# Gated attention's lead-in: four tiles in a row, a quarter rounded earlier, the context split on GpSimd

### Which function is being tuned?

```python
def _div_clamp_fp8(x, scale):
    y = jnp.clip(x.astype(jnp.float32) / scale, -FP8_MAX, FP8_MAX)
    y = y.astype(jnp.bfloat16).astype(jnp.float32)
    return _fp8_roundtrip(y)
...
ln_out = _ln(hidden_states, ln_w, ln_b)
q = _fp8_linear_pertensor(ln_out, wq, wq_scale, q_in_scale).reshape(b, s, g, hpg, d)
q = _ln(q, qln_w, qln_b)
k = _fp8_linear_pertensor(ln_out, wk, wk_scale, k_in_scale).reshape(b, s, g, d)
k = _ln(k, kln_w, kln_b)
v = _fp8_linear_pertensor(ln_out, wv, wv_scale, v_in_scale).reshape(b, s, g, d)
core = _gqa(q, k, v).reshape(b, s, nh * d)
...
kvx = jnp.einsum('bsi,oi->bso', cond, w_kv_x)
```

### What was edited?

- The first unit's four tiles are projected one after another, tiles 2 and 3 into banks 4 to 7 (where the turned rows lay), and turned one after another.
- VectorE rounds the third quarter behind the second, ahead of step 0; before, in the midst of step 0.
- ScalarE takes the last quarter out of PSUM ahead of step 0 (into the tile pT) and scales its two halves between later pieces of step 0.
- The split of the context leaves ScalarE (high part) and VectorE (low part) at the end of step 0; GpSimd does it in pieces of 256 columns at the start.
- The sums, centring and splitting of the second set of weights move from steps 0 and 1 into step 1.

```diff
+        CTX_PIECES = TOKENS // 256
...
+        def tile_bank(h, i):
+            return (ROW_BANKS[0], ROW_BANKS[2])[i - 2] if h == 0 and i >= 2 else PROJ + 2 * (i % 2)
...
-                if n >= 2:
-
-                    pe.wait_ge(s["tk_copied"], n - 1)
+                if 2 <= n < 4:
+
+                    pe.wait_ge(s["affine_done"], 2 * CH * (n - 1))
+                if n >= 4:
+
+                    before = n - 2 if n >= 6 else n - 4
+                    pe.wait_ge(s["tk_copied"], before + 1)
                     if i % 2 == 0:
-                        pe.wait_ge(s["tq_copied"], n // 2)
+                        pe.wait_ge(s["tq_copied"], before // 2 + 1)
...
-            for h in range(UNITS):
+            for i in range(4):
+                project(0, i)
+            for i in range(4):
+                turn_tile(0, i)
+            for h in range(1, UNITS):
                 step(h)
...
+                if h == 1:
+                    for c in range(CH):
+                        weights_high(1, c)
...
-                if h == 0:
-                    weights_high(1, 0)
-                if h == 0:
-
-                    act.wait_ge(s["c_in"], 16)
-                    for c in range(CH):
-                        nc.scalar.copy(ctx_hi[:, c, :], ctx_in[:, c, :]).then_inc(s["c_high"], 1)
...
+            def first_step():
+                for i in range(4):
+                    squares(0, i)
+                    copy_values(0, i)
+                scale_rows(3, 0)
+                keys(0, 0)
+                keys(0, 1)
+                scale_rows(3, 1)
+                keys(0, 2)
+                keys(0, 3)
...
+            affine_rows(3)
+            first_step()
+            for h in range(1, UNITS):
                 step(h)
...
+            pieces = [(c, slice(256 * n, 256 * n + 256)) for c in range(CH) for n in range(CTX_PIECES)]
+            pool.wait_ge(s["c_in"], 16)
+            for c, cols in pieces:
+                nc.gpsimd.tensor_copy(ctx_hi[:, c, cols], ctx_in[:, c, cols]).then_inc(s["c_high"], 1)
+            for n, (c, cols) in enumerate(pieces):
+
+                pool.wait_ge(s["c_high"], n + 1)
+                nc.gpsimd.tensor_tensor(ctx_lo[:, c, cols], ctx_in[:, c, cols], ctx_hi[:, c, cols].bitcast(F32), ALU.subtract
+                                        ).then_inc(s["c_low"], 1)
...
-                if h == 0:
-
-                    quantise_rows(2)
                 if is_unit(h - 2):
                     quantise(h - 2, 1)
-                if ahead and h % 2 == 0:
+                if own and h % 2 == 0 or h == 1:
                     sum_weights(g + 1, 0)
+                if h == 1:
+                    centre_weights(1, 0)
...
+                if h == 1:
+                    sum_weights(1, 1)
+                    centre_weights(1, 1)
...
+                if h == 1:
+                    for c in range(CH):
+                        weights_low(1, c)
...
-                    for c in range(CH):
-
-                        dve.wait_ge(s["c_high"], c + 1)
-                        nc.vector.tensor_tensor(ctx_lo[:, c, :], ctx_in[:, c, :], ctx_hi[:, c, :].bitcast(F32), ALU.subtract
-                                                ).then_inc(s["c_low"], 1)
...
             quantise_rows(1)
+            quantise_rows(2)
 
             dve.wait_ge(s["acc_zeroed"], 1)
```

More of the change, by code:

```diff
@@ L219, in project @@
                 n, par = 4 * h + i, h // 2 % 2
-                first, tokens = PROJ + 2 * (i % 2), slice((4 * (h % 2) + i) * P, (4 * (h % 2) + i) * P + P)
+                first, tokens = tile_bank(h, i), slice((4 * (h % 2) + i) * P, (4 * (h % 2) + i) * P + P)
                 if i == 0 and h % 2 == 0:
@@ L226, in project @@
                     pe.wait_ge(s["quantised"], 2 * h + i // 2 + 1)
-                if n >= 2:
-                    pe.wait_ge(s["tk_copied"], n - 1)
+                if 2 <= n < 4:
[3 more added lines that the diff above has]
+                    pe.wait_ge(s["tk_copied"], before + 1)
                     if i % 2 == 0:
-                        pe.wait_ge(s["tq_copied"], n // 2)
+                        pe.wait_ge(s["tq_copied"], before // 2 + 1)
                 if n == 8:
-                    pe.wait_ge(s["c_low"], CH)
+                    pe.wait_ge(s["c_low"], CH * CTX_PIECES)
                 for bank, col, width, kind, wcol in PRODUCTS[par]:
@@ L248, in turn_tile @@
             def turn_tile(h, i):
-                n, bank = 4 * h + i, PROJ + 2 * (i % 2)
+                n, bank = 4 * h + i, tile_bank(h, i)
                 pe.wait_ge(s["normed"], n + 1)
@@ L418, in squares @@
                 for j in range(6):
-                    bank = PROJ + 2 * (i % 2) + j // 4
+                    bank = tile_bank(h, i) + j // 4
                     if j == 4:
@@ L430, in copy_values @@
                     act.wait_ge(s["pv_ready"], 4 * (h - 3) + 4)
-                nc.scalar.copy(v_rows[:, h % 3, i, :], ps[:, PROJ + 2 * (i % 2) + 1, 256:512]).then_inc(s["v_copied"], 1)
+                nc.scalar.copy(v_rows[:, h % 3, i, :], ps[:, tile_bank(h, i) + 1, 256:512]).then_inc(s["v_copied"], 1)
             def keys(h, i):
-                t, kind = 4 * (h % 2) + i, h // 2 % 2
+                t, kind, bank = 4 * (h % 2) + i, h // 2 % 2, tile_bank(h, i)
                 act.wait_ge(s["tk_ready"], 4 * h + i + 1)
@@ L438, in keys @@
                     nc.scalar.activation(qT[:, 2 * t:2 * t + 2].rearrange("p b h s -> p h b s"),
-                                         ps[:, PROJ + 2, :].rearrange("p (h b s) -> p h b s", h=2 * HPG, b=2),
+                                         ps[:, bank, :].rearrange("p (h b s) -> p h b s", h=2 * HPG, b=2),
                                          ACT.Identity, bias=vec[:, V_HLN + 2 * kind + 1:V_HLN + 2 * kind + 2],
                                          scale=vec[:, V_HLN + 2 * kind:V_HLN + 2 * kind + 1])
-                nc.scalar.activation(kT[:, :, t * P:t * P + P], ps[:, PROJ + 2 * (i % 2) + 1, 0:2 * P].rearrange("p (r n) -> p r n", r=2),
+                nc.scalar.activation(kT[:, :, t * P:t * P + P], ps[:, bank + 1, 0:2 * P].rearrange("p (r n) -> p r n", r=2),
                                      ACT.Identity, bias=vec[:, V_HLN + 5 + 2 * kind:V_HLN + 6 + 2 * kind],
@@ L463, in probs_out @@
                 act.wait_ge(s["pt_ready"], 2 * u + r + 1)
+                if 2 * u + r == 0:
+                    act.wait_ge(s["scaled"], 8 * 4)
                 if 2 * u + r > 0:
@@ L483, in step @@
                     take(h - 2, 1)
-                if h % 2 == 1 and g + 1 < GROUPS:
+                if h % 2 == 1 and 0 < g < GROUPS - 1:
                     weights_high(g + 1, 1)
@@ L487, in step @@
                     keys(h, 1)
-                if h == 0:
-                    scale_rows(3)
                 if here:
@@ L521, in _, with turned_rows, affine_rows, scale_rows @@
             act.wait_ge(s["params_ready"], 6)
-            def scale_rows(q):
+            def turned_rows(q):
+                return lnT if q < 3 else pT[:].rearrange("p q m -> p (q m)")
+            def affine_rows(q):
                 act.wait_ge(s["rows_turned"], q + 1)
-                if q > 0:
+                if 0 < q < 3:
                     act.wait_ge(s["scaled"], 8 * q)
                 for c in range(CH):
-                    nc.scalar.activation(lnT[:, c * 256:c * 256 + 256], ps[:, ROW_BANKS[q], c * 256:c * 256 + 256], ACT.Identity,
+                    nc.scalar.activation(turned_rows(q)[:, c * 256:c * 256 + 256], ps[:, ROW_BANKS[q], c * 256:c * 256 + 256], ACT.Identity,
                                          bias=vec[:, V_LNB + c:V_LNB + c + 1], scale=vec[:, V_LNW + c:V_LNW + c + 1]
                                          ).then_inc(s["affine_done"], 1)
-                if q >= 2:
+            def scale_rows(q, c):
+                if q >= 2 and c == 0:
                     act.wait_ge(s["quantised"], q - 1)
-                for c in range(CH):
[L535 to L538, removed]
+                act.wait_ge(s["affine_done"], CH * q + c + 1)
+                for t in range(4):
+                    nc.scalar.activation(scaled16[:, q % 2, c, t, :], turned_rows(q)[:, c * 256:c * 256 + 256], ACT.Copy,
+                                         scale=r_in[:, CH * t + c:CH * t + c + 1]).then_inc(s["scaled"], 1)
+            def first_step():
[8 more added lines that the diff above has]
+                keys(0, 3)
             def tail():
@@ L548, in tail @@
                 take(LAST, 1)
[L550 to L555, removed]
+            for q in range(3):
+                affine_rows(q)
+                for c in range(CH):
+                    scale_rows(q, c)
+                if q == 0:
+                    for c in range(CH):
+                        weights_high(0, c)
+            affine_rows(3)
+            first_step()
+            for h in range(1, UNITS):
                 step(h)
@@ L679, in queries @@
```

(16 more changed lines are left out.)

### What does the profiler show before the change?

How to read it: one execution, slowest core, us unless ns; L and a number is a source line. 1 busy time by engine, 2 the same in 40 slices (tenths; PEclk the granted TensorE clock), 3 DMA queues, 4 the chain that set the end, 5 groups by cost and what they waited for, 6 DMA issues and landing times. The chain is left out here.

```text
span 910.2 us, 16736 instructions
## 1 busy us (share of the span) xinstructions
PE 823.5 (90%) x6132; PEld 662.6 (73%) x6132; DVE 702.3 (77%) x1061; ACT 532.2 (58%) x1516; POOL 336.4 (37%) x477
## 2 busy tenths in 40 slices
PE   1588999999999999976999999998999997999997
PEld 1477888888888888863778888886655554888886
DVE  7897999999999998797564555557898895665643
ACT  5767877877788777723543333334677774333332
POOL 1234444444444444414333332212285543122410
PEclk9979999999999999989999999999999998999999
DMA  4101010101010100007223333221000001112001
GB/s 166 47 2 70 2 70 2 71 1 71 1 71 2 71 1 25 2 1 271 52 99 117 104 121 111 79 70 46 27 1 2 2 1 69 35 36 69 0 1 47
DMA packets 13707, 46.30 MB, mean 51 GB/s; under 512 B 1952, under 2 KB 5376, under 8 KB 11328
## 3 DMA queue, kind: packets, MB, share of 16 engines
q1 hardware_dynamic: 13488, 45.27, 14.6%
q10 hardware_dynamic: 144, 0.03, 0.0%
HBM read 44.12 MB, written 1.18 MB: 50 GB/s over the span
## 5 line engine op out<-in xcount | busy, mean ns | idle before, releaser
L423 ACT ACTIVATE square<-ps 128x128 bf16<-128x128 f32 x384 | 101.7, 302 | 7.6 <-PE ps L242 6.2
L1361 POOL TENSOR_TENSOR moe_w_lo<-moe_w_all,moe_w_hi 128x384 fp32r<-128x384 f32 x48 | 56.2, 1203 | 121.8 <-ACT moe_w_hi L1471 121.8
L242 PE MATMUL ps<-wt_hi,xq 128*128 128x512 f32 (+1 forms) x256 | 88.0, 362 | 10.7 <-DVE wt_lo L654 10.7
L579 POOL TENSOR_TENSOR rstd<-rstd,half_neg 128x6 f32<-128x6 f32 x64 | 93.4, 1459 | 5.0
L584 POOL TENSOR_TENSOR probs<-probs,total 128x512 f32<-128x512 f32 x32 | 44.7, 1398 | 127.2 <-DVE total L700 127.2
L423 ACT ACTIVATION_READ_ACCUMULATOR square<-ps 128x1 f32 x384 | 87.6, 233 | 0.0
L1980 ACT ACTIVATE ca_probs<-ps 128x512 f32<-128x512 f32 x128 | 69.5, 595 | 28.1 <-PE ps L1894 26.9
L1487 ACT CAST moe_in_hi<-moe_inner 128x512 fp32r<-128x512 f32 x48 | 29.8, 621 | 93.5 <-DVE moe_inner L1568 93.5
L242 PE MATMUL ps<-wt_lo,xq 128*128 128x512 f32 (+1 forms) x256 | 83.4, 347 | 0.0
L1400 PE MATMUL ps<-moe_hT_hi,moe_w_hi 128*128 128x512 f32 x192 | 75.8, 395 | 5.0 <-POOL moe_w_lo L1361 4.4
L2065 DVE TENSOR_REDUCE context_mx<-ps 128x4 f32<-128x1024 f32 x64 | 75.9, 1211 | 2.2 <-PE ps L1863 2.1
(11 more groups left out here) (240 smaller groups left out, 2405.9 us busy)
## 6 DMA issues: line engine op xcount, KB each, us to landing
moe_w_all<-in_experts SPq DMA_DIRECT2D x8, 1152.0 KB, 5.9
w_in<-in_wt SPq DMA_DIRECT2D x8, 1024.0 KB, 5.7
moe_shares<-route_rows SPq DMA_DIRECT2D x14, 384.0 KB, 3.7
wp_in<-in_wp SPq DMA_DIRECT2D x8, 512.0 KB, 3.5
moe_shares<-route_rows SPq DMA_DIRECT2D x14, 256.0 KB, 3.9
ffn_codes<-in_codes SPq DMA_DIRECT2D x8, 384.0 KB, 3.2
ffn_w_scales<-in_code_scales SPq DMA_DIRECT2D x8, 384.0 KB, 3.8
moe_shares<-route_rows SPq DMA_DIRECT2D x14, 128.0 KB, 3.6
```

Source lines behind the costliest of these rows:

```text
L242: last = mm(ps[:, first + bank, col:col + width], left[:, c, tokens], w[:, c, wcol:wcol + width], start=(j == 0), stop=(j == len(steps) - 1))
L423: last = nc.scalar.activation(square[:, i % 2, j, :], ps[:, bank, (j % 4) * P:(j % 4) * P + P], ACT.Square, scale=float(HD) ** -0.5, accum ...
L579: nc.gpsimd.tensor_tensor(rstd[:, i % 2, :], rstd[:, i % 2, :], k.half_neg[:, 0:6], ALU.pow).then_inc(s["rstd_ready"], 1)
L1361: last = nc.gpsimd.tensor_tensor(w_lo[:, b, cols], w_all[:, b, cols], w_hi[:, b, cols].bitcast(F32), ALU.subtract)
```

### What were the times without the change?

| | |
|---|---|
| median time of 3 runs | 910.57 us (910.3 to 912.99) |
| profiled execution, its own time | 912.29 us |
| its span in the profile | 910.2 us |
| TensorE busy | 823.5 us (90% of the span) |
| VectorE busy | 702.3 us (77%) |
| ScalarE busy | 532.2 us (58%) |
| GpSimd busy | 336.4 us (37%) |

### What was predicted before the run?

VectorE's in-order queue and its waits were taken to bind the lead-in. Step 1 starting 9.9 us earlier, less 2.5 for GpSimd's pieces and 1.2 for late low weights, gave 6.2 us net: 904.2 us, range 899.5 to 908.5.

### What happened to the run time?

Change in run time: +1.2%.

The changed kernel took 925.22 us (median of 6 runs, 916.65 to 926.72) against 910.75 us before (6 runs, 910.3 to 912.99): the ratio recorded over all runs is 1.0123, 95% interval 1.0094 to 1.0152 (the medians alone give 1.0159). Four of the six runs lie at 925.2 to 926.7 and two at 916.7 and 917.7. The profiled execution is one of the first group: 926.72 us, span 924.9.

The account below looks back on a forecast made before the run.

Parts of the forecast that it names:

- An earlier step 2 should carry through to the end: From step 2's first normalisation (81.00 us) VectorE is nearly without idle, so the forecast lead should last to the kernel's end.
- Third quarter rounded behind the second, the end at 36.4 us: Lead-in, VectorE: second rounding ends at 30.8 us, the third quarter's takes 5.6 more, with four tiles projected by then.
- 9.9: Lead-in: microseconds by which step 1 was to start earlier, before what GpSimd's pieces and the moved weight work give back.
- GpSimd's split beside VectorE's rounding costs 2.5 us: Lead-in: GpSimd's sixteen pieces run during the first roundings; three to four VectorE operations slowed, some 2.5 us in all.
- the estimate of 0.8: Lead-in: about 0.8 us for one GpSimd subtraction of 256 columns, estimated from 1203 ns for 384 columns.
- Step 1 takes 1.2 us longer: Step 1 takes on 3.8 us of weight sums and centring, mostly in idle time; late low weights delay step 2's projections.
- the 6.2 us forecast: Whole kernel: net gain forecast, 9.9 less 2.5 for GpSimd's pieces and 1.2 for the late low weights.
- The strongest way to the other side: Lead-in: GpSimd's pieces cost twice the estimate and queue ahead of reciprocal roots; step 0 12 us late, about 913 us; slower 0.07.
- 904.2 us: Whole kernel: forecast time; faster was given 0.80, within 0.3% 0.13, slower 0.07.

### Why was the prediction wrong?

The main cause: the change moved the seam between the second and the third stage in time, counted from the last change of TensorE's clock. The seam's first wait came 198.0 us after the clock's last rise, where it had come 199.5 us after it. Waits that the clock had survived (1.60, 0.48, 0.67 and 0.69 us within seven us) now took it from 2.4 to 1.2 GHz for 37.6 us, at 635.77 us of the profile. That costs 14.3 us, counted between the first wait of the seam (0.46 us ahead of before) and the last attention products of the third stage (13.81 us behind). With work put into two of those waits the changed kernel took 910.64 us; with its seam moved by 1.6 us of useless products, to 199.5 us after the last rise, 911.89; and the old kernel with its seam moved by 2.0 us, to 201.1, took 919.09, with the clock at half for 17.1 us from the same seam on. That the position decides is shown by these runs; why one position holds the clock and another loses it stays open.

- **"An earlier step 2 should carry through to the end."** This step failed, and with it the sign. In the two profiles compared, the lead was carried unchanged through the part in which VectorE has almost no idle time: 1.69 us at step 3 (102.85 to 101.16), 1.70 at the first expert product (426.60 to 424.90). It was not carried through the start of the second stage, where 1.24 us went as the earlier start met a longer stretch of half clock (6.07 us of work in it instead of 3.32), nor through the seam behind that stage, where 14.3 us went. The prediction followed engines and queues, and took every later stage as a fixed length.
- **Third quarter rounded behind the second, the end at 36.4 us.** Right in kind. It ended at 40.14 us (37.85 + 2.29). Four tiles were projected in a row, and step 1 began 4.62 us earlier, not the 7.4 that 9.9 less 2.5 for GpSimd would leave.
- **GpSimd's split beside VectorE's rounding costs 2.5 us.** Undersized. The first projection came 3.46 us later. Of that, 2.16 us came in the first rounding (7.80 us from its start to the next operation, 5.64 before), 0.47 in the low weights behind it, and 0.83 ahead of it. The eight subtractions of 256 columns took 11.31 us, 1.41 each, against the estimate of 0.8. VectorE's timeline of after, the first rounding with GpSimd at work, and the second without:

```profile
17.40 1.22 DVE L97 TENSOR_SCALAR scaled<-scaled 128x2048 bf16<-128x2048 bf16 x1
18.65 1.10 DVE L98 TENSOR_SCALAR power<-scaled 128x2048 uint16<-128x2048 uint16 x1
...
22.58 2.70 DVE L101 TENSOR_TENSOR xq<-scaled,power 128x2048 fp32r<-128x2048 bf16 x1
...
28.58 0.68 DVE L97 TENSOR_SCALAR scaled<-scaled 128x2048 bf16<-128x2048 bf16 x1
29.29 0.69 DVE L98 TENSOR_SCALAR power<-scaled 128x2048 uint16<-128x2048 uint16 x1
```

  GpSimd's side of the same stretch, and a root taken later beside the last rounding (the same operation took 1.32 us at 42.99 and at 53.53):

```profile
14.55 11.31 POOL L604 TENSOR_TENSOR ctx_lo<-ctx_in,ctx_hi 128x256 fp32r<-128x256 f32 x8
...
49.92 3.37 POOL L617 TENSOR_TENSOR rstd<-rstd,half_neg 128x6 f32<-128x6 f32 x1
```

  Each side slows the other, and the prediction priced VectorE's side alone. VectorE then waits 1.21 us at 53.32 for the slow root. The Trainium skill, "GPSIMD Engine Reference", section 1 (Specifications), names the pairs that contend: GpSimd shares its SBUF interfaces with VectorE, with contention from VectorE instructions in a two-port mode or with two SBUF inputs. The trace agrees for the operations with two inputs (2.70 instead of 2.29 us for the last operation of the rounding). Those with one input slowed as well (1.10 to 1.22 instead of 0.69), but whether they ran in a two-port mode no trace shows; the weight sums, a reduction, kept their 0.94 us.
- **Step 1 takes 1.2 us longer.** It took 2.27 us longer (25.33 against 23.06), and the low weights are only part of it. They end at 71.7 us, and TensorE waits 1.33 us for them. Then the ten products of step 2's first tile take 4.33 us (71.79 to 76.12) where they took 2.45 (75.00 to 77.45), since the clock lay at half from 65.74 to 75.98 us. VectorE waits 2.53 us at 78.65; how the 2.27 us divide was not tested. TensorE's timeline, the first product of that tile and of the next, after and then before:

```profile
71.79 0.79 PE L250 MATMUL ps<-wt_hi,xq 128*128 128x512 f32 x1 [1.33 <-DVE wt_lo L690]
...
76.12 0.39 PE L250 MATMUL ps<-wt_hi,xq 128*128 128x512 f32 x1
```
```profile
75.00 0.50 PE L242 MATMUL ps<-wt_hi,xq 128*128 128x512 f32 x1
...
77.45 0.40 PE L242 MATMUL ps<-wt_hi,xq 128*128 128x512 f32 x1
```

  Step 2 added another 0.66. Of the 6.2 us forecast, 1.7 were left at step 3 in this pair of profiles. In two other profiles of the old lead-in step 3 begins at 100.44 and 100.60 us, ahead of the changed kernel's 101.16, so even the 1.7 lies within what one execution differs from another.
- **The strongest way to the other side** was named as GpSimd making the lead-in 12 us late. That did not happen; the time still ended on the other side, by a mechanism that no sentence had.
- **904.2 us.** The sum gives 910.57 less 6.2, which is 904.4; the slip of 0.2 us changes nothing.

With the clock held at the seam in both kernels, by the same work put into its waits, the change is worth 1.0 us (medians of 910.64 against 911.68; the runs overlap). The forecast of 6.2 us would have been too high even so.

How the clock is granted is described in the Trainium skill, "TensorE: Matmul & The Clock Gate", Part 1 (the HAM clock gate): throttled is the default state and activity releases it, and the monitor runs freely, not from the start of the kernel. The second point agrees with the profiles: with the changed lead-in the first fall of the clock lies at 17.96 us in one and at 54.40 in another. Releasing was slower here than that wording suggests, and the measurement decides: between 640 and 670 us TensorE was busy 5.00 of every 5 us at half clock, and the rise came only at 673.32.

### What carries over to other kernels?

A change that moves a later stage by a microsecond or two can cost TensorE's clock there, with the same work and the same waits: here a move of 1.6 us decided over 13.3 us. Look along the whole span for stretches whose clock lies lower than before, ahead of any search within the part that was edited. Where a tuned kernel has a row of short TensorE waits at a stage boundary, fill them with spare products: here that cost nothing in the kernel that held the clock (911.68 against 911.97 us) and gave back 14.6 us in the one that did not. And price work moved to GpSimd on both sides: here the first rounding on VectorE took 2.16 us longer beside it, and GpSimd's own pieces took 1.41 us each instead of the 0.8 estimated.

### What did the runs show of the hardware that was not expected?

- Useless work made a kernel faster: 1.6 us of repeated products took the changed kernel from 925.22 to 911.89 us.
- The outcome repeats although the first clock changes need not lie at the same times: every run of the changed kernel lost time (6 of 6), and every run with the seam moved by 1.6 us took 911.0 to 913.7 us (10 of 10). In the four profiles of the changed lead-in the work in half clock at the start of the expert products was 6.06 to 6.16 us, with first falls of the clock from 17.96 to 54.40 us; in the three of the old lead-in it was 3.32 to 4.03. Why it repeats so closely was not tested.
- How long the clock stayed low differed: 37.6 us in the profile of after, and 17.1 both in the changed kernel with its seam 0.45 us later and in the old kernel with its seam 2.0 us later. The two runs of the changed kernel at 917 us would fit the shorter stretch, but no profile of such a run was taken. What decides the length stays open; between 640 and 650 us TensorE was busy 5.00 of every 5 us in all three.
